# Expert gates applied to token-major products on their way out of PSUM, in a kernel of two attention layers and a mixture of experts

## The edit

The gates are no longer applied to the hidden units. The steps `turn` and `gate`, the constants `picks` and `idh`, and VectorE's product on `hid` are gone. `cut` now waits for the gelu of its block alone. `route` writes fp32 gates in token-major layout with one instruction in place of three, with the factor 1/64 in them.

`down u c` no longer adds up over a unit. Each step has a bank of its own with four regions of 128 columns, one for each of two experts and two tiles. The matmuls are as many as before, in another loop order. VectorE then makes four instructions for each step: product times gate of the token (a scalar for each partition) plus what is summed so far, `x12` at first. A region can be read only when the whole step is done, since TensorE signals once at its end. The sums of one tile follow each other with a wait on the semaphore `added`.

`ORDER` is a new one throughout, also for layers A and B. It has 11 fillers for 10: none before the first transposition, ten in layer A's part, one in layer B's (seven and three before).

```diff
-D_STEPS = {... ("M", "down"), ("M", "gate"), ("W", "bias")}
-A_STEPS = {...} | {("M", "logits"), ("M", "turn"), ("M", "up")}
+D_STEPS = {... ("M", "down"), ("W", "bias")}
+A_STEPS = {...} | {("M", "logits"), ("M", "up")}
...
                 if step == "cut":
-                    act.wait_ge(d_free, d_done("M", "gate", u, c))
+                    act.wait_ge(a_free, a_done("M", "up", u, c))
-                if step == "turn":
-                    act.activation(gates_t[u][:, :], ps[0:2 * E, 0:T], ACT.Copy).then_inc(a_free, 1)
...
                 if step == "down":
-                        pe.wait_ge(d_free, d_done("M", "gate", u, c))
+                        pe.wait_ge(a_free, a_done("M", "up", u, c))
-                    for k in range(UPS):
+                    for n in range(BLOCK_EXPERTS):
+                        parts = range(n * UPS // BLOCK_EXPERTS, (n + 1) * UPS // BLOCK_EXPERTS)
...
                         for i in range(TILES):
+                            to = (n * TILES + i) * P
+                            for k in parts:
+                                f, start, stop = UPS * c + k, k == parts[0], k == parts[-1]
...
-                    last.then_inc(full if closing(at) == at else down_done, 1)
+                    last.then_inc(full, 1)
...
+                if step == "down":
+                    c = args[1]
+                    joined = 3 * (UPS * u + c)
+                    for n in range(BLOCK_EXPERTS):
+                        for i in range(TILES):
+                            if (c, n) != (0, 0):
+                                if n == 1:
+                                    dve.wait_ge(added, joined + i + 1)
...
+                            e = BLOCK_EXPERTS * c + n
+                            to = (n * TILES + i) * P
+                            before_it = (x12 if (c, n) == (0, 0) else acc)[u][:, i, :]
+                            last = dve.scalar_tensor_tensor(acc[u][:, i, :], ps[:, to:to + P], gates[u][:, i, e:e + 1], before_it, ALU.mult, ALU.add)
...
                 if step == "route":
-                    dve.scalar_tensor_tensor(gate, share[u][:, :, :], 1.0, half, ALU.add, ALU.mult)
-                    link(dve.scalar_tensor_tensor(gates[u][:, :, 0, :], share[u][:, :, :], 1.0, half, ALU.add, ALU.mult))
-                    dve.tensor_tensor(gates[u][:, :, 1, :], gate, gates[u][:, :, 0, :], ALU.subtract).then_inc(gates_made, 1)
-                if step == "gate":
-                    dve.tensor_tensor(h, h, gs, ALU.mult).then_inc(d_free, 1)
+                    dve.scalar_tensor_tensor(gates[u][:, :, :], share[u][:, :, :], 1.0, half, ALU.add, ALU.mult).then_inc(gates_made, 1)
```

More of the change, by code:

```diff
@@ L45 @@
 ORDER = """
[L46 to L60, removed]
@@ L66 @@
[L66 to L80, removed]
@@ L81 @@
[L81 to L85, removed]
+W split 0 | W vals 0 | A pack 0 | A in 0 | W split 1 | A qk 0 0 | A qk 0 1 | A in 1 | W bias 0 | W split 2 | W busy 0
@@ new lines @@
+A in 2 | A in 3 | W busy 1 | A pack 1 | A qk 1 0 | A v 0 | W vals 1 | W wide 0 | A qk 1 1 | A max 0 0 | A max 0 1
+W load 0 | W busy 2 | A max 0 2 | W busy 3 | A max 0 3 | A qk 2 0 | W busy 4 | A max 0 4 | W busy 5 | A max 0 5
+A mt 0 0 | A qk 2 1 | W busy 6 | A max 0 6 | W busy 7 | A exp 0 0 | A max 0 7 | W busy 8 | A exp 0 1 | A max 1 0
+W load 1 | A exp 0 2 | A max 1 1 | A mt 0 1 | A qk 3 0 | W busy 9 | A exp 0 3 | W load 2 | A max 1 2 | A max 1 3
+A v 1 | A max 1 4 | A pv 0 0 | A exp 0 4 | A max 1 5 | A split 0 | A qk 3 1 | A pv 0 1 | A exp 0 5 | A split 1
@@ new lines @@
+M cut 0 1 | M up 0 3 | M tanh 1 | B ut 3 | M in 2 | M route 0 | M route 1 | M cut 0 2 | M rank 2 | M up 1 0 | M up 1 1
+M logits 2 | B ot 3 | M down 0 0 | M cut 1 0 | M up 1 2 | M down 0 1 | B proj 3 | M tanh 2 | M down 0 2 | M cut 1 1
+M cut 1 2 | B z 3 | M down 0 3 | M down 1 0 | M up 1 3 | M in 3 | M up 2 0 | M down 1 1 | M up 2 1 | M end 0
+M cut 2 0 | M logits 3 | M rank 3 | M down 1 2 | M cut 2 1 | M down 1 3 | M up 2 2 | M route 2 | M cut 2 2
+M down 2 0 | M up 2 3 | M up 3 0 | M tanh 3 | M up 3 1 | M down 2 1 | M end 1 | M cut 3 0 | M cut 3 1 | M down 2 2
@@ L86 @@
+M down 2 3 | M up 3 2 | M end 2 | M route 3 | M down 3 0 | M down 3 1 | M up 3 3 | M down 3 2 | M down 3 3 | M end 3
 """
@@ L95 @@
 D_STEPS = {("A", "in"), ("B", "in"), ("M", "in"), ("A", "qk"), ("B", "qk"), ("A", "max"), ("B", "max"), ("A", "ut"),
-           ("B", "ut"), ("A", "proj"), ("B", "proj"), ("M", "down"), ("M", "gate"), ("W", "bias")}
-A_STEPS = {(s, k) for s in "AB" for k in ("v", "mt", "exp", "pv", "ot")} | {("M", "logits"), ("M", "turn"), ("M", "up")}
+           ("B", "ut"), ("A", "proj"), ("B", "proj"), ("M", "down"), ("W", "bias")}
+A_STEPS = {(s, k) for s in "AB" for k in ("v", "mt", "exp", "pv", "ot")} | {("M", "logits"), ("M", "up")}
 P_STEPS = {("W", "busy")}
@@ L121, in opens @@
 def opens(step):
-    return step[1] == "logits" or step[1] == "pv" and step[3] % 2 == 0 or step[1] == "down" and step[3] == 0 or step[1] == "mask"
+    return step[1] == "logits" or step[1] == "pv" and step[3] % 2 == 0 or step[1] == "mask"
 def inside(step):
@@ L346, in down_read @@
             u, c = divmod(n, UPS)
-            return (d_full, d_done("M", "down", u, c)) if c == UPS - 1 else (down_done, (UPS - 1) * u + c + 1)
+            return d_full, d_done("M", "down", u, c)
         def hid_read(n):
@@ L776, in _ @@
                     last.then_inc(full, 1)
[L777 to L782, removed]
-                if step == "gate":
-                    c = args[1]
-                    if c == 0:
-                        pe.wait_ge(a_free, a_done("M", "turn", u))
-                    banks_read(at)
-                    for n in range(BLOCK_EXPERTS):
-                        last = pe.matmul(ps[:, n * T:(n + 1) * T], picks[:, BLOCK_EXPERTS * c + n, :], gates_t[u][:, :], start=True, stop=True)
-                    last.then_inc(full, 1)
                 if step == "down":
@@ L950, in _ @@
                     four = ps[:, P:2 * P]
-                    half, gate = (ps[:, n * TILES * E:(n + 1) * TILES * E].rearrange("p (t e) -> p t e", e=E) for n in (2, 4))
+                    half = ps[:, 2 * TILES * E:3 * TILES * E].rearrange("p (t e) -> p t e", e=E)
                 if step == "rank":
```

106 lines of the change are left out of this document (61 added, 45 removed).

## The program it belongs to

```python
x = layernorm(x + attention_A(x))            # 16 heads of 8, rope, no mask, biases
x1 = x + attention_B(layernorm(x) * ln1_w)   # causal
# mixture of experts, on x2 = layernorm(x1) * ln2_w; E = 8 experts, F = 256, C = 128, top 2
probs = softmax(x2 @ router_w)
rw, sel = top_k(probs, 2); rw = rw / rw.sum(-1)
h = gelu(einsum('nc,ecf->enf', x2, w1e))     # up, exact gelu
y_all = einsum('enf,efc->nec', h, w2e)       # down
y = (take(y_all, sel) * rw).sum(1)           # only two experts of a token count
x = layernorm(x + attn + y)
```

## Baseline

| | |
|---|---|
| time, median of 3 runs | 180.9 us (180.37 to 181.96) |
| the profiled execution | 182.08 us; span of its slowest core 180.4 us |
| spans of the 8 cores | 175.6 to 180.4 us |
| busy share of the span | TensorE 92%, VectorE 80%, ScalarE 62%, GpSimd 53% |
| chain of waits | TensorE 65%, VectorE 19%, ScalarE 5% |

### One profiled run, no edit

The page is one execution under the profiler, slowest core; times in us unless marked ns, Lnnn a source line. Parts: engine busy times, 40 slices in busy tenths (PEclk is TensorE's granted clock), DMA queues, the critical chain, the costliest instruction groups (busy, mean ns, idle before and its releaser), DMA issues.

```text
span 180.4 us, 5097 instructions; the slowest of 8 cores (175.6 to 180.4 us)
## 1 busy us (share of the span) xinstructions
PE 165.7 (92%) x2073; PEld 110.4 (61%) x2073; DVE 144.4 (80%) x307; ACT 112.3 (62%) x178; POOL 94.8 (53%) x136
## 2 busy tenths in 40 slices
PE   8969789789889999799999999999999999999980
PEld 5746433343433655354645755567898899889980
DVE  7889999997999999769986998598739549593264
ACT  3221175656778767637989987999873755746400
POOL 6257908046050070502887689885547882765511
PEclk9978978996999999969999999999999999999998
DMA  5734221322601032002032000000000000001002
GB/s 148 176 99 98 74 47 35 116 60 89 117 5 62 28 64 75 18 0 88 3 65 93 2 0 5 5 0 4 0 4 0 5 0 5 0 29 33 0 0 58
DMA packets 12081, 7.70 MB, mean 43 GB/s; under 512 B 1929, under 2 KB 11914, under 8 KB 12058
## 3 DMA queue, kind: packets, MB, share of 16 engines
q1 hardware_dynamic: 11770, 7.06, 15.1%
q10 hardware_dynamic: 288, 0.33, 0.7%
HBM read 3.65 MB, written 0.52 MB: 23 GB/s over the span
## 4 chain that ended last, share of the span: by engine, by line
PE 65%; DVE 19%; ACT 5%; issue 5%; DMA 2%; POOL 2%; POOLq 0%; SPq 0%; DVEq 0%
PE psum L600 24%; PE psum L734 13%; DVE mx L914 10%; PE psum L689 5%; PE psum L674 4%; PE psum L717 4%; ACT pt L563 3%; PE psum L813 3%; PE psum L605 3%; DMA qk<-qs 2%; PE psum L789 2%; PE psum L756 2%; DVE qk L858 2%; DVE rot L897 2%; PE psum L633 1%
## 5 line engine op out<-in xcount | busy, mean ns | idle before, releaser
L563 ACT ACTIVATE pt<-psum 128x1024 f32<-128x1024 f32 (+1 forms) x64 | 56.6, 917 | 12.0 <-PE psum L717 11.3
L914 DVE TENSOR_REDUCE mx<-psum 128x4 bf16<-128x1024 f32 x32 | 37.4, 1219 | 1.9 <-PE psum L689 1.9
L917 DVE TENSOR_REDUCE mx<-psum 128x6 bf16<-128x768 f32 x32 | 29.6, 951 | 4.6 <-PE psum L689 4.6
L734 PE MATMUL psum<-pt,v 128*32 128x256 f32 (+1 forms) x512 | 32.2, 376 | 0.4 <-ACT pt L563 0.2
L504 POOL TENSOR_TENSOR cuts<-hid,cuts 128x512 f16<-128x512 f32 x22 | 24.9, 1161 | 14.2 <-ACT cuts L588 14.2
L979 DVE TENSOR_TENSOR hid<-hid,psum 128x1024 f32<-128x1024 f32 x16 | 19.2, 1218 | 14.0 <-ACT hid L579 11.5
L481 POOL TENSOR_TENSOR rstd<-ve,halfc 128x2 f32<-128x2 f32 (+1 forms) x12 | 9.8, 818 | 33.0 <-DVE ve L941 22.8
L475 POOL TENSOR_SCALAR_AFFINE_SELECT pt<-pt 128x512 f32<-128x512 f32 x32 | 20.1, 639 | 12.9 <-ACT pt L563 12.3
L689 PE MATMUL psum<-qk 31*128 31x128 f16 (+1 forms) x320 | 22.5, 249 | 2.5 <-DMA qk<-qs 1.1
L579 ACT ACTIVATE hid<-psum 128x1024 f32<-128x1024 f32 x16 | 16.4, 1022 | 12.7 <-POOL cuts L504 7.7
L600 PE MATMUL psum<-xs,w1s 128*128 128x256 f16 x192 | 23.0, 273 | 0.0
(11 more groups left out here) (114 smaller groups left out, 247.2 us busy)
## 6 DMA issues: line engine op xcount, KB each, us to landing
qk<-qs SPq DMA_DIRECT2D x24, 128.0 KB, 2.2
hid<-in_w SPq DMA_DIRECT2D x8, 128.0 KB, 2.7
w2s<-in_w SPq DMA_DIRECT2D x8, 128.0 KB, 3.4
xin<-in_x SPq DMA_DIRECT2D x4, 128.0 KB, 4.2
out<-z SPq DMA_DIRECT2D x4, 128.0 KB, 1.8
ropes<-in_rope SPq DMA_DIRECT2D x1, 256.0 KB, 4.0
pt<-in_w_a ACTq DMA_DIRECT2D x1, 192.0 KB, 4.2
pt<-in_w_b SPq DMA_DIRECT2D x1, 192.0 KB, 3.7
```

Source lines behind the costliest of these rows:

```text
L563: act.activation(pt[pt_at[at] % PT_SLOTS][:, :, 0:n], src, ACT.Exp, scale=SCALE).then_inc(a_free, 1)
L734: last = pe.matmul(ps[32 * j:32 * j + 32, start:T], v[u][:, kt, 2 * (J * (q // 2) + j) + q % 2, :], probs, start=kt == 0 and q % 2 == 0, s ...
L914: dve.tensor_reduce(mx[u][:, 1:3, heads], ps[:, :].rearrange("p (h t n) -> p t h n", t=TILES, h=2), AX.X, ALU.max).then_inc(d_free, 1)
L917: dve.tensor_reduce(mx[u][:, :, heads], blocks, AX.X, ALU.max).then_inc(d_free, 1)
```

## Timing with the edit

The edit saved 3.3% of the run time.

The changed kernel takes 175.01 us (median of 4 runs, 174.48 to 175.56) against 180.63 us for the kernel before in the same comparison: ratio 0.967, 95% interval 0.960 to 0.975. Its parts did not all come out: two terms of the sum are wrong and nearly cancel.

What follows compares the result with a forecast made beforehand. TensorE's stream was taken to set the end from about 100 us on. Products -4.7, tail +0.4 and fillers -0.8 sum to -5.1 us, so 180.9 us becomes 175.8, range 173.0 to 179.3.

Steps and rivals of the forecast that it cites:

- TensorE's products, -4.7 us: Expert stage: gate products (4.0 us) and turn products (0.7) leave TensorE's gapless stream and come off the end.
- The tail, +0.4 us: After the last matmul: four sums wait for the last down instead of two, adding 2 x 0.20 us, upper bound 0.56.
- VectorE in the stage, 25.6 us: Expert stage: VectorE's busy time falls from 33.8 to 25.6 us (upper bound 29.2), so it is no bound.
- Fillers, -0.8 us: Second attention layer: two fillers fewer where TensorE is nearly full, worth 0 to 1.5 us, half taken.
- The DMA wait and the later qk 3: Ahead of the maxima of units 1 and 3: covered DMA wait against qk 3 moved closer, -1.1 to +0.8 us, taken as zero.
- The expert part's order: Expert stage: new order walked, cuts found covered with 0.3 us margin at the tightest place, so cost nothing.
- Gain turned into a wait: Expert stage: bare chain gelu, copy, subtraction (4.35 us) gives back nearly all, 180.1 us; chance 0.23 for 177.5 to 181.
- Cold start: Kernel start: no early fillers, so TensorE's clock stays low; some 2 us loss well possible; slower kernel, with unseen waits, 0.07.
- Early stages gain too: Before the experts: covered DMA wait and more early fillers give 6 us less low clock, 2 us gained, 173.8; chance 0.20.
- fixed cost of small instructions: VectorE's split into small sums: four estimated at 1.03 us by the skill, taken as 0.9, against 1.22 for one product.

Runs made afterwards that it cites:

- mech_only: The changed kernel with the order of before, only its turn and gate steps taken out: 177.43 us, ratio 0.979 to the kernel before.
- gates_back: mech_only with the 32 gate products back in their old places, read by nobody: 181.91 us, ratio 1.004 to the kernel before.
- b_fillers_gone: The kernel before without its three fillers in layer B: 183.33 us, ratio 1.010 to the kernel before.
- order_only_ab: The kernel before with the new order for all steps ahead of the first expert step, gates as before: 181.45 us against 181.12, ratio 0.998.
- m_order_only: The changed kernel with the old order up to the first expert step, its own order from there on: 176.05 us, ratio 0.968 to the kernel before.
- after_again: The changed kernel measured once more, nothing altered: 174.72 us, ratio 0.964 to the kernel before.
- fill_start_again: Second run of the changed kernel with one filler ahead of the first transposition and one behind it: 173.49 us, ratio 0.958 to the kernel before.

## Review

### Why the prediction was right, and where it was not

- **TensorE's products, -4.7 us: right.** mech_only took 4.4 us off the stage and lost 0.5 us more to a wait, so the products are 4.9 us. gates_back brings it all back. The bound was read rightly: 53.04 of 53.1 us.
- **The tail, +0.4 us: right in mechanism, too small.** It measured +0.6, just past my upper bound of 0.56. The mis-sized term is the sum's duration. I took 0.28 us from the old sum, which has a constant; one with a scalar for each partition takes 0.34, and the pace goes from 0.20 to 0.26. A nearer row was in the trace: the normalisation, with two such scalars, 0.60 us for two tiles.
- **VectorE in the stage, 25.6 us: wrong, without consequence.** It has 33.3 of 48.7 us in mech_only, past my upper bound of 29.2. The 60 sums recorded in the stage take 16.8 us where I had 14.4 for all 64. Instructions that I left as they were got dearer: the eight normalisations take 7.2 us instead of 3.4. That makes 31.8 us; what the last 1.5 are stays open.
- **Fillers, -0.8 us: wrong.** The failed step is "one instead of three stands in the second layer, where it has nearly none (21.82 of 22 us)". A busy TensorE is not a bound when part of its work is filler. b_fillers_gone shows VectorE busy for 12.34 of 13 us in the fillers' stretch and no gain from taking them out, and in order_only_ab the fastest core does not move. What the attention order gives and takes lies in the clock of single cores, which this term did not have.
- **The DMA wait and the later qk 3, taken as zero: no error seen.** TensorE of before waits 1.1 us for this DMA; after 40 us no core of the changed kernel waits for one. Nor is the fastest core of order_only_ab, with the same order, any faster for it.
- **The expert part's order, taken at nothing: wrong, -1.4 us.** I walked the new order and found it covered, but never walked the old one without its gates, where the cover has a hole. The hole is 0.5 us; some 0.7 more come off the same stage without a wait that the rows show, so that part of the cause stays open. I had asked whether the new order would spoil the gain and not what it adds. The stage of the changed kernel (49.07 us) has 1.6 us of attention products in it that stood ahead of it before, which is why it looks longer than mech_only's.
- **The sum.** I had -4.7 + 0.4 - 0.8 = -5.1. The runs give -4.4 + 0.6 for the mechanism, -1.4 for the expert part's order, and from m_order_only to the changed kernel the ratio goes from 0.968 to 0.967 and 0.964 in its two comparisons, another -0.2 to -0.8 us, which is no more than the intervals: -5.4 to -6.0 in all. That the total fell so near the forecast is in part luck: two terms missed by 0.8 and 1.4 us in opposite directions.
- **The rivals.** *Gain turned into a wait*: its mechanism is there, in mech_only, for 0.5 us of 4.35; the new order removes it. *Cold start*: its mechanism is there too. The first 12 query products took 2.80 us instead of 1.47 on the slowest core, in after_again the late core is the one with a granted clock of 0.51 from 9 to 15 us, and fill_start_again gets 1.2 us back. It was no reason for a slower kernel, and stays below the 2 us that I had given as well possible. The Trainium skill ("TensorE: Matmul & The Clock Gate", what's actually happening) has the low clock as the default that activity lifts; these rows agree. *Early stages gain too*: this is there as well. With the new attention order the low clock of 25 to 50 us is gone on every core of nine profiled executions. The changed kernel keeps little of it, since its start without fillers puts a low clock elsewhere. With the start fillers it is 2.6 to 2.8 us against m_order_only, somewhat more than the 2 us of the prediction; that the clock is the reason is read from the rows of the single cores; no run separates it from the order.
- On the fixed cost of small instructions ("VectorE: DVE Perf Modes" of the Trainium skill, on the TRN2 errata), the page's figure gives an estimated 258 ns for a sum. Measured were 281 ns with a constant and 343 with a scalar for each partition. The measurement decides: the split is still cheaper than the 1.22 us product, but by 0.1 us a block and not by the 0.3 that I had.

### What to carry to other kernels

Price products on the bound engine from the chain of waits, and take a busy stretch for a bound only after its fillers are subtracted. When a change comes with a new order, walk both orders, since the old one with the work removed can have a hole that the new one closes. On a program of eight cores look at the fastest core and the spread apart: an edit can leave the fastest core as it is and still take 1.2 us off the time. And look at the granted clock of each core in each stretch before calling a change worth nothing, since a gain and a loss can hide in one zero.

### What the runs showed of the hardware that was not expected

- A scalar operand for each partition adds 0.06 us to a VectorE instruction of 128 columns out of PSUM (0.343 for 0.281 us), with all waits left as they were.
- VectorE's normalisation of a tile, both operands in SBUF, takes 0.34 us when GpSimd does not subtract and up to 1.20 us while it does. No run took the subtractions away; the reading rests on which instructions are slow. Here both tiles take 2.03 us, inside GpSimd's 4.51 us from 155.32, where two tiles took 0.60 at the end of before:

```profile
155.66 2.03 DVE L828 TENSOR_SCALAR z<-ya,mv,rstd 128x128 f32<-128x128 f32 x2
```
```profile
155.32 4.51 POOL L495 TENSOR_TENSOR cuts<-hid,cuts 128x512 f16<-128x512 f32 x4 [2.42 <-ACT cuts L579]
```

- Two matmuls of 16 partitions between products of 128 cost 0.32 us on the chain, where eight in a row cost 0.97, so 0.24 a pair.
- The granted clock reads 1.00 in the stretch from 6 to 9 us of the changed kernel, in which 12 products of 256 columns take 2.80 us, 0.233 each, the pace of 1.2 GHz. The pace is to be trusted there, not the record:

```profile
6.00:9.00 3.00, 2.94 (x14) 2.02 (x15) 1.54 (x4) 0.52 (x1) 0.80 (x2) 1.00 0.77 199
```
